# Third layer's cross attention: one bounded weight from one difference

## The diff under test

Numerator and denominator are divided by A: the weight of the newest token relative to the state becomes F = E / A = exp(u + k - o). The code computes r = o_prev + w - k with one operation a half, then e2 = exp(-max(r, 0)), a2 = exp(min(r, 0)) and f = exp(-max(r, w + u - 40) + w + u), so that F is at most e^40. The output is (p + F v) / (q + F). GpSimd makes the three clamps with tensor_scalar; its products and sums are gone. The two rows that depend on w alone are prepared in the stage before. VectorE's order in one iteration is now the maxima of batch n, the sums of n-1, the residual and statistics of n-3, the quotients of n-2.

```diff
--- before.py
+++ after.py
@@ -2050,6 +2050,8 @@
                     yield from norm_vector("l2x", nf, None, [q // 4 - 1])
                 if q in (8, 16):
                     yield from turned_vector("l2x", q // 4 - 2, high)
+                if q == 13:
+                    yield from wkv_rows()
             v.wait_ge(*(yield loaded[6], "all"))
             v.tensor_scalar(ndb, W["db6"], -1.0, None, ALU.mult).then_inc(*vs.up(s, "bias"))
@@ -2145,10 +2147,13 @@
                 g.wait_ge(*(yield as_, s, "squares", b))
                 rsqrt_gpsimd(r2[:, c], ssq[:, c], 1.0 / D, 1e-6).then_inc(*gs.up(s, "r2", b))
             g.wait_ge(*(yield vs, s, "ffn", NB - 1))
+            g.memset(wseg, 0.0).then_inc(*gs.up("l2x", "zero"))
             for b in range(NB):
                 x_b, nf_b = x_of(b), nf[:, b * CB:(b + 1) * CB]
                 g.tensor_tensor(x_b, x_b, nf_b, ALU.add).then_inc(*gs.up(s, "x", b))
             yield from norm_gpsimd("l2x", range(3))
+            g.wait_ge(*(yield vs, "l2x", "decay"))
+            g.memset(wseg.rearrange("p (k t) -> p k t", k=KH)[:, :, 0:1], -1.0e38).then_inc(*gs.up("l2x", "first"))
             yield MEET
         def sync():
@@ -2158,16 +2163,33 @@
         return tensor, vector, scalar, gpsimd, sync
+    wseg, key_more, least = work[:, 0:512], tiny[:, 74:76], tiny[:, 76:78]
+    FAR = 40.0
+    def wkv_rows():
+        v.wait_ge(*(yield gs, "l2x", "zero"))
+        v.wait_ge(*(yield loaded[7], "all"))
+        for k in range(KH):
+            v.tensor_scalar(wseg[:, k * S:(k + 1) * S], wseg[:, k * S:(k + 1) * S], W["wu7"][:, k:k + 1], None, ALU.add).then_inc(*vs.up())
+        vs.all("l2x", "decay")
+        v.tensor_tensor(key_more, W["wu7"][:, 0:KH], W["wu7"][:, KH:2 * KH], ALU.add).then_inc(*vs.up())
+        v.wait_ge(*vs.now())
+        v.tensor_scalar(least, key_more, -FAR, None, ALU.add).then_inc(*vs.up("l2x", "least"))
     def l2_cross():
         s = "l2x"
         BIG = -1.0e38
         nf = big_a[:, 0:NB * CB]
         c = Cut(arena_a)
-        buf = [[*(c.take(KH * (S + 1)) for _ in range(3)), *(c.take(512) for _ in range(6))] for _ in range(2)]
+        buf = [[*(c.take(KH * (S + 1)) for _ in range(3)), *(c.take(512) for _ in range(4))] for _ in range(2)]
         c = Cut(big_b)
         rest = [[work[:, 512 * (b + 1):512 * (b + 2)], c.take(512), c.take(512)] for b in range(NB)]
-        wseg = work[:, 0:512]
         def seg(r):
             return r.rearrange("p (k t) -> p k t", k=KH)
@@ -2192,125 +2214,112 @@
                                 for i in range(TB) for k in range(KH)]).then_inc(*ts.up(s, "y", b))
             yield MEET
+        def maxima(b):
+            on, _, _, r, _, _, _ = buf[b % 2]
+            kt = keys(b)
+            v.wait_ge(*(yield xt_of(s, b)))
+            if b >= 2:
+                v.wait_ge(*(yield gs, s, "far", b - 2))
+            for k in range(KH):
+                v.tensor_tensor_scan(nxt(on)[:, k], seg(wseg)[:, k], kt[:, k], BIG, ALU.add, ALU.max).then_inc(*vs.up())
+            v.wait_ge(*vs.now())
+            for k in range(KH):
+                v.scalar_tensor_tensor(seg(r)[:, k], prev(on)[:, k], W["wu7"][:, k:k + 1], kt[:, k], ALU.add, ALU.subtract).then_inc(*vs.up())
+            vs.all(s, "less", b)
+        def sums(b):
+            _, pn, qn, _, e2, a2, f = buf[b % 2]
+            d2, d3, d4 = rest[b]
+            v.wait_ge(*(yield as_, s, "e2", b))
+            v.tensor_tensor(seg(d2), seg(e2), values(b), ALU.mult).then_inc(*vs.up())
+            v.wait_ge(*(yield as_, s, "a2", b))
+            for k in range(KH):
+                v.tensor_tensor_scan(nxt(qn)[:, k], seg(a2)[:, k], seg(e2)[:, k], 0.0, ALU.mult, ALU.add).then_inc(*vs.up())
+            v.wait_ge(*(yield as_, s, "f", b))
+            v.wait_ge(*vs.now())
+            v.tensor_tensor(seg(d4), seg(f), prev(qn), ALU.add).then_inc(*vs.up(s, "denominator", b))
+            for k in range(KH):
+                v.tensor_tensor_scan(nxt(pn)[:, k], seg(a2)[:, k], seg(d2)[:, k], 0.0, ALU.mult, ALU.add).then_inc(*vs.up())
+            v.tensor_tensor(seg(d3), seg(f), values(b), ALU.mult).then_inc(*vs.up())
+            v.wait_ge(*vs.now())
+            v.tensor_tensor(seg(d3), seg(d3), prev(pn), ALU.add).then_inc(*vs.up(s, "numerator", b))
+        def quotients(b):
+            d2, d3, d4 = rest[b]
+            v.wait_ge(*(yield as_, s, "inverse", b))
+            v.wait_ge(*vs.now())
+            v.tensor_tensor(d4, d4, d2, ALU.mult).then_inc(*vs.up())
+            v.tensor_tensor(d3, d3, d2, ALU.mult).then_inc(*vs.up())
+            v.wait_ge(*vs.now())
+            v.tensor_scalar(d4, d4, -1.0, 2.0, ALU.mult, ALU.add).then_inc(*vs.up())
+            v.wait_ge(*vs.now())
+            v.tensor_tensor(d3, d3, d4, ALU.mult).then_inc(*vs.up(s, "y", b))
         def vector():
-            v.wait_ge(*(yield gs, s, "zero"))
-            v.wait_ge(*(yield loaded[7], "all"))
-            for k in range(KH):
-                v.tensor_scalar(wseg[:, k * S:(k + 1) * S], wseg[:, k * S:(k + 1) * S], W["wu7"][:, k:k + 1], None, ALU.add).then_inc(*vs.up())
-            vs.all(s, "decay")
             v.wait_ge(*(yield gs, s, "starts"))
-            for n in range(NB + 2):
-                if n == 1:
+            v.wait_ge(*(yield gs, s, "first"))
+            for n in range(NB + 3):
+                if n < NB:
+                    yield from maxima(n)
+                if n == 0:
                     yield from norm_vector(s, nf, None, [3])
                 if 0 <= n - 1 < NB:
-                    b = n - 1
-                    on, pn, qn, no, ea, e1, a2, e2, ev = buf[b % 2]
-                    d2, d3, d4 = rest[b]
-                    v.wait_ge(*(yield as_, s, "e2", b))
-                    v.tensor_tensor(seg(d2), seg(e2), values(b), ALU.mult).then_inc(*vs.up())
-                    v.wait_ge(*(yield as_, s, "a2", b))
-                    for k in range(KH):
-                        v.tensor_tensor_scan(nxt(qn)[:, k], seg(a2)[:, k], seg(e2)[:, k], 0.0, ALU.mult, ALU.add).then_inc(*vs.up(s, "q", b, k))
-                    v.wait_ge(*vs.now())
-                    for k in range(KH):
-                        v.tensor_tensor_scan(nxt(pn)[:, k], seg(a2)[:, k], seg(d2)[:, k], 0.0, ALU.mult, ALU.add).then_inc(*vs.up(s, "p", b, k))
-                    v.wait_ge(*vs.now())
-                    v.wait_ge(*(yield as_, s, "ea", b))
-                    v.tensor_tensor(seg(d3), seg(ea), prev(pn), ALU.mult).then_inc(*vs.up())
-                    v.wait_ge(*vs.now())
-                    v.wait_ge(*(yield gs, s, "ev", b))
-                    v.tensor_tensor(d3, d3, ev, ALU.add).then_inc(*vs.up(s, "used", b))
+                    yield from sums(n - 1)
+                if 0 <= n - 3 < NB:
+                    v.wait_ge(*(yield ts, s, "y", n - 3))
+                    finish(s, n - 3, banks[2 + n - 3].f)
                 if 0 <= n - 2 < NB:
-                    v.wait_ge(*(yield ts, s, "y", n - 2))
-                    finish(s, n - 2, banks[2 + n - 2].f)
+                    yield from quotients(n - 2)
+            yield MEET
+        def scalar():
+            yield from norm_scalar(s, nf, None, [3])
+            for n in range(NB + 3):
                 if n < NB:
                     b = n
-                    on, pn, qn, no, ea, e1, a2, e2, ev = buf[b % 2]
-                    kt = keys(b)
-                    v.wait_ge(*(yield xt_of(s, b)))
-                    v.wait_ge(*vs.now())
+                    _, _, _, _, e2, a2, f = buf[b % 2]
+                    a.wait_ge(*(yield gs, s, "e2", b))
+                    a.activation(e2, e2, ACT.Exp, scale=-1.0).then_inc(*as_.up(s, "e2", b))
+                    a.wait_ge(*(yield gs, s, "a2", b))
+                    a.activation(a2, a2, ACT.Exp).then_inc(*as_.up(s, "a2", b))
+                    a.wait_ge(*(yield gs, s, "far", b))
                     for k in range(KH):
-                        v.tensor_tensor_scan(nxt(on)[:, k], seg(wseg)[:, k], kt[:, k], BIG, ALU.add, ALU.max).then_inc(*vs.up(s, "on", b, k))
-                    v.wait_ge(*vs.now())
-                    for k in range(KH):
-                        v.scalar_tensor_tensor(seg(no)[:, k], kt[:, k], W["wu7"][:, KH + k:KH + k + 1], prev(on)[:, k], ALU.add, ALU.max).then_inc(*vs.up(s, "no", b, k))
-                    v.tensor_tensor(seg(e2), kt, nxt(on), ALU.subtract).then_inc(*vs.up(s, "e2", b))
-                    v.wait_ge(*vs.now())
-                    v.tensor_tensor(seg(ea), prev(on), seg(no), ALU.subtract).then_inc(*vs.up(s, "ea", b))
+                        a.activation(seg(f)[:, k], seg(f)[:, k], ACT.Exp, scale=-1.0, bias=key_more[:, k:k + 1]).then_inc(*as_.up())
+                    as_.all(s, "f", b)
+                if n == 1:
+                    yield from turned_scalar(s, 3, high)
                 if 0 <= n - 1 < NB:
                     b = n - 1
                     d2, d3, d4 = rest[b]
-                    v.wait_ge(*(yield as_, s, "inverse", b))
```

(71 more changed lines are left out.)

## The program it belongs to

```python
def _wkv(w, u, k, v):
    def step(carry, kv_t):
        p, q, o = carry
        kt, vt = kv_t
        no = jnp.maximum(o, u + kt)
        A = jnp.exp(o - no)
        E = jnp.exp(u + kt - no)
        y = (A * p + E * vt) / (A * q + E)
        no2 = jnp.maximum(w + o, kt)
        A2 = jnp.exp(w + o - no2)
        E2 = jnp.exp(kt - no2)
        return ((A2 * p + E2 * vt, A2 * q + E2, no2), y)
    init = (zeros, zeros, full(-1e38))
    ...
x = x + _L2_xattn_ref(4, 256, 256, w, u, _layernorm(x), ctx_2048)
```

## Where the time went without the edit

| | |
|---|---|
| time, median of 3 (lowest to highest) | 1814.21 us (1812.83 to 1814.66) |
| the profiled execution | 1812.66 us, its span 1811.1 us |
| busy in the whole span | PE 1489.1, PEld 1105.8, DVE 1165.6, ACT 819.4, POOL 779.3 us |
| this stage | from 1098.6 (first instruction after the barrier) to 1174.2 us |
| first scan on VectorE | 1100.19 us |
| start of the products of each batch (L2210) | 1105.85, 1123.89, 1142.05, 1160.22 us |
| two scans for the maxima (L2233) | 1.27 us in each batch |
| two scans for q (L2213) in batches 1 to 3 | 1.26 us in each batch |
| two scans for p (L2216) | 2.21 us in each batch |
| residual and statistics (L403 to L399), batch 0 | 1130.24 to 1132.12 us |
| table loads on ScalarE (L2263, L2265) | 2 a batch, 1283 ns each |

### One profiled run, no edit

One profiled execution on the slowest core, in us unless ns is written; L12 is line 12 of the kernel. 1 busy time (PEld: TensorE's weight loads), 2 busy tenths in 40 slices (PEclk: granted clock), 3 DMA queues, 4 the chain that ended last, 5 costly groups with the idle time before them and its releaser, 6 DMA issues. The chain is left out here.

```text
span 1811.1 us, 27105 instructions
## 1 busy us (share of the span) xinstructions
PE 1489.1 (82%) x8792; PEld 1105.8 (61%) x8792; DVE 1165.6 (64%) x2989; ACT 819.4 (45%) x2142; POOL 779.3 (43%) x1207
## 2 busy tenths in 40 slices
PE   3899996899999939999897892066677779959999
PEld 3566773588888713333575782025455569958888
DVE  2587786345555569898456327896977679972222
ACT  2244442143343448888415213346666468842111
POOL 3498882056555547667322104555545322220000
PEclk9799997899999965555699896577998989978999
DMA  5100001100000035554500000020000030000000
GB/s 216 56 7 7 1 2 38 73 13 7 7 1 1 1 61 100 94 91 91 193 8 1 1 1 26 12 87 1 1 1 1 1 141 2 2 1 1 7 6 12
DMA packets 98379, 62.21 MB, mean 34 GB/s; under 512 B 88896, under 2 KB 93376, under 8 KB 96448
## 3 DMA queue, kind: packets, MB, share of 16 engines
q1 hardware_dynamic: 98240, 60.48, 12.4%
HBM read 38.44 MB, written 1.05 MB: 22 GB/s over the span
## 5 line engine op out<-in xcount | busy, mean ns | idle before, releaser
L101 PE MATMUL banks<-normed_t,arena_a 128*128 128x256 f32 x1120 | 258.9, 387 | 3.0 <-PEq L3235 3.0
L101 PEld LDWEIGHTS banks<-normed_t,arena_a 128*128 128x128 f32 x1120 | 217.1, 195 | 34.8 <-issue 4.2
L446 POOL TENSOR_TENSOR lut_weights<-lut_weights,arena_b 128x536 f32<-128x536 f32 x128 | 179.2, 1400 | 122.4 <-DVE arena_b L436 112.6
L605 POOL TENSOR_SCALAR work<-work,small 128x256 f32<-128x256 f32 (+1 forms) x384 | 176.5, 477 | 81.4 <-DVE small L597 81.2
L101 PE MATMUL banks<-arena_a 64*128 64x512 bf16 (+1 forms) x384 | 161.6, 540 | 30.8 <-PEq L3235 18.6
L1615 ACT ACTIVATE arena_a<-banks,work 128x1024 uint8<-128x1024 f32 x128 | 154.0, 1204 | 47.2 <-DVE work L1553 40.5
L1551 DVE TENSOR_REDUCE work<-banks 128x1 f32<-128x1024 f32 x128 | 155.3, 1214 | 24.2 <-PE banks L101 24.2
L1645 POOL TENSOR_SCALAR arena_a<-arena_a 128x1024 bf16<-128x1024 uint8 x128 | 132.2, 1045 | 63.8 <-DMA arena_a<-arena_a 60.5
L107 PE MATMUL banks<-identity,work 128*128 128x128 f32 x968 | 134.3, 280 | 20.2 <-ACT work L550 8.5
L585 ACT ACTIVATE work<-banks,small 128x256 f32<-128x256 f32 (+1 forms) x258 | 115.1, 458 | 61.7 <-DVE small L572 58.1
L107 PEld LDWEIGHTS banks<-identity,work 128*128 128x128 f32 x968 | 113.7, 146 | 35.0 <-POOL work L605 13.9
(11 more groups left out here) (406 smaller groups left out, 3397.7 us busy)
## 6 DMA issues: line engine op xcount, KB each, us to landing
arena_a<-in_L3f_wg SPq DMA_DIRECT2D x1, 4096.0 KB, 13.7
arena_b<-in_lut_idx SPq DMA_DIRECT2D x8, 268.0 KB, 2.7
arena_b<-in_L_wqn SPq DMA_DIRECT2D x1, 2048.0 KB, 12.5
arena_b<-in_L_wo SPq DMA_DIRECT2D x1, 2048.0 KB, 17.4
arena_a<-in_L_wq SPq DMA_DIRECT2D x1, 2048.0 KB, 7.6
arena_a<-in_L_wo SPq DMA_DIRECT2D x1, 2048.0 KB, 13.2
arena_a<-arena_a SPq DMA_TRANSPOSE x128, 2.5
arena_b<-in_L2f_gv SPq DMA_DIRECT2D x1, 2048.0 KB, 8.4
```

The source lines that it names most:

```text
L101: ins = t.matmul(out, lhs_t, rhs, start=start and i == 0, stop=stop and i == n - 1)
L446: g.tensor_tensor(o, o, lut_t[j % 2], ALU.add).then_inc(*summed.up(c * LUT + j))
L605: ins = g.tensor_scalar(e[:, c], e[:, c], A.rl[n % 2][:, 2 * hh + i:2 * hh + i + 1], 0.0, ALU.mult, ALU.add)
```

## Forecast, written ahead of the run

VectorE was taken to bound the third layer's cross attention. Its 75.6 us would fall to 51 to 52, 24 us at most, less about half of 11 us lost beside GpSimd: net about 20, so 1794 us, range 1787 to 1803.

## Timing with the edit

Faster: a run takes 1.0% less time than it did.

The changed kernel takes 1797.4 us (median of 4 runs, 1789.6 to 1799.8) against 1814.4 us for the kernel before (4 runs, 1812.8 to 1815.4). The ratio is 0.990, with a 95% interval of 0.987 to 0.993, so the gain is 17 us, somewhere between 13 and 24.

What follows compares the result with a forecast made beforehand.

Steps and rivals of the forecast that it cites:

- its mechanism: Third layer's cross attention: VectorE, busy 18.45 of 19 us a batch, sets the span; work and losses it sheds come off.
- about 5.5 us a batch: Third layer's cross attention: time VectorE loses to GpSimd in scalar_tensor_tensor, p scans, a subtraction and two products, per batch.
- The sum: Third layer's cross attention: at most 24 us removed, part given back to GpSimd's single-source operations, net about 20 us less.
- VectorE's undisturbed work and the unavoidable edges of the stage: Changed stage: about 11.9 us a batch, 47.5 for four, plus start, norm, first exponentials, last transposition: 51 to 52 us.
- What single-source clamps would cost VectorE: Changed stage: GpSimd keeps about 2.9 us a batch; losing all costs VectorE 11 us, half or a little less assumed.
- Memsets and w rows moved to the stage before: Feed-forward before the stage: 1.2 us of memsets and decay rows move where VectorE waits for TensorE.
- ScalarE's chain with its two table loads a batch: Changed stage: ScalarE's chain, table loads included, has a whole iteration of VectorE's as slack.
- The side that I feared: Two layers behind the stage: TensorE, with 24 us less rest, gets some 4% less clock; about 1818 us; slower 0.02.

## Review

### Why the prediction was right

The prediction was 1794 us, in a range of 1787 to 1803, and its mechanism holds.

**The main cause.** VectorE no longer runs beside GpSimd's two-source instructions (tensor_tensor, which reads two tiles; the clamps are tensor_scalar, which reads one). With the old kernel's VectorE operations all kept and GpSimd's six large operations a batch taken out, the stage fell from 75.8 to 55.4 us, and VectorE's busy time from 71.3 to 49.2 us. So 22.1 of 71.3 us were time that VectorE lost beside GpSimd, 5.5 us a batch. The prediction had said "about 5.5 us a batch", from single groups that were twice as long as the same operation elsewhere. The actual change ends at 54.5 us.

**It is the two-source instructions, not the work handed to GpSimd.** With GpSimd's 24 operations replaced by tensor_scalar of the same size, VectorE lost 56.1 - 49.2 = 6.9 us instead of 22.1, though GpSimd was busier (48.0 against 42.3 us). Per 128x512 operation on GpSimd that is 0.29 instead of 0.92 us. From the other end: a changed kernel left alone by GpSimd would keep VectorE busy for about 45.8 us (an estimate: 49.2, less four tensor_tensor of 0.69 and the 0.6 us of the w rows that left the stage). The changed kernel shows 48.65 us, and with its clamps turned into two-source products 55.6 us: 0.24 and 0.81 us lost for each 128x512. The swap changed the operation together with the number of sources, tensor_scalar for tensor_tensor; no run tells the two apart.

The Trainium skill, page "SBUF — State Buffer", section "Who interferes with whom", says that a VectorE instruction with two SBUF inputs contends with a GpSimd instruction that reads SBUF, and calls the shared ports an exclusive lock. That the two contend agrees with these runs. With two-source products the lock fits as well: there two scans, 1.26 us together when undisturbed, ended 0.55 us after one product of GpSimd's and 0.55 us after the next. With single-source clamps it doesn't: a scan ran for 1.09 us and ended 0.33 us before the clamp of 1.86 us beside it (spans on GpSimd are rough). The section doesn't tell GpSimd's instructions by their sources; here that changed the loss threefold.

**The sum.** Four terms were in it:

- VectorE's undisturbed work and the unavoidable edges of the stage, put at 51 to 52 us, though the parts given for it (47.5 for four batches and 3.1 for the edges) make 50.6: 45.8 us of work (the estimate above) and 5.9 us idle give 51.7.
- What single-source clamps would cost VectorE: I took half of 11 us or a little less. By the estimate above it was 2.8 us. Here two errors met and partly cancelled, which is luck. GpSimd's clamps took 5.5 us a batch and not the 2.9 that I had scaled from the 477 ns of another stage (a mean with 128x128 instructions in it; the 128x256 ones took 495); and VectorE lost an eighth of that time, not half of it.
- Memsets and w rows moved to the stage before: free, as forecast (138.17 against 138.18 us for that stage). There VectorE waits for TensorE. In a second pair of profiles, with plain copies in place of 144 transposing DMAs far ahead in both kernels, that stage took 141.6 against 138.5 us, at a granted clock of 0.91 against 0.94; two further kernels with the moved rows took 137.3 and 138.1.
- ScalarE's chain with its two table loads a batch: no wait in the steady state, as forecast. One wait of 0.9 us and one of 0.3 show in the first batch.

So the stage gained 21.3 us, where the sum said about 20.

**Fewer operations and the new order** are worth little by themselves: 0.8 us of stage lie between the old program without GpSimd and the changed one with its clamps. By VectorE's busy time the fewer operations save 3.4 us, and the remaining loss beside the clamps, 2.8 us, takes most of it back. What the new formula mainly bought is that GpSimd needs only one source. Whether the old order of VectorE would have held in the changed kernel was not tried.

**The side that I feared**, a shorter rest of TensorE at the granted clock 0.50 and some 4% less clock afterwards (a figure that no row had given), didn't come. Lengthening the changed kernel's stage from 54.5 to 76.4 us with thirty additions on VectorE that nobody reads cost 21.4 us in all, and the stages behind took 639.7 us, not less than the 638.6 without them.

**The 3.4 us between 1794 and 1797.4** lie in unchanged code, which took back more than the 1.3 us by which the stage beat the sum. In the profiled pair the changed kernel was 2.0 us late at the start of the stage and took 4.1 us longer behind it: 1.6 in the 275 us right behind, 2.6 in the fourth layer's cross attention (244.6 against 242.0 us; there the programs overlap, with 242.0 to 243.2 us in four profiles of the old and 242.0 to 244.6 of the new), nothing in the last 119 us. The prediction had no term for that, and it isn't all chance. In each of eight profiled kernels, four with the old program of the stage and four with the new one, the first layer's stretch from 62 to 283 us took 220.3 to 220.7 us with the old and 222.0 to 222.6 with the new, and the 275 us behind the stage 274.9 to 275.9 against 276.7 to 277.4. In the first of these the granted clock from 90 to 93 us was 1.00 in all four old and 0.50 to 0.57 in all four new, while the code is the same. What in the new program brings that about stays open. So does its worth in the median: with plain copies in place of 144 transposing DMAs far ahead of the stage, in both kernels, the medians lie 21.1 us apart, the whole gain of the stage; but single executions of one kernel spread over 10 us and more, and four fix a median only to some us.

### What to carry to other kernels

When an elementwise instruction of VectorE has a mean of twice its usual in one stage, look at what GpSimd does in the same microseconds before counting operations. The loss doesn't show as idle time: the scalar_tensor_tensor here had a mean of 1228 ns beside GpSimd's products and of 482 without them. Here a 128x512 tensor_tensor on GpSimd took 0.8 to 0.9 us from a saturated VectorE that reads two tiles, more than the 0.69 us of doing it on VectorE. Rewriting the formula so that GpSimd's share has one source (a clamp, a scale) kept the help at a third of that price.

### What the runs showed of the hardware

- Not expected: a GpSimd tensor_scalar of 128x512 in fp32 took 1.6 to 1.7 us beside VectorE in this stage, no less than the two-source one (1.2 to 1.6 us); one of 128x256 took 1.1 us. Cost on GpSimd and damage to VectorE are different things. I had scaled 2.9 us a batch from a 128x256 instruction of 477 ns elsewhere.
- Losses of VectorE for each 128x512 instruction of GpSimd: 0.81 and 0.92 us with two sources, 0.24 and 0.29 with one, in two different programs (the first of each pair by the estimate of 45.8 us).
- Kernels that run the same instructions up to about 1010 us differed in TensorE's granted clock long before that: 1.00 against 0.50 to 0.57 from 90 to 93 us, in four profiles of either program. The kernels with the lower clock fell back by 1.6 us there.
- A longer rest of TensorE (76.4 instead of 54.5 us, granted clock 0.52 and 0.51) gave the stages behind nothing that could be measured.
